# Attention with a routed mixture of experts: rotary halves swapped by transfers, experts two steps later, sends and loads rescheduled

### What does this kernel compute?

```
xn = layernorm(x)                                   # x: (8, 512, 128) float32
out = x + attention(xn) + experts(xn)

q, k, v = heads(xn @ W_Q.T), heads(xn @ W_K.T), heads(xn @ W_V.T)   # 16 heads of 8
q = q * cos + rotate_half(q) * sin                  # rotate_half: (x0, x1) -> (-x1, x0) in each pair
k = k * cos + rotate_half(k) * sin
attention = (softmax(q @ k.T / sqrt(8)) @ v) @ W_O.T

w, idx = top_k(softmax(xn @ Wg.T), 2); w = w / w.sum()              # 8 experts, hidden size 352
experts = sum over the two chosen e of w_e * W2[e] @ (silu(W1[e] @ xn) * (W3[e] @ xn))
```

### What does the change do?

For the batches after the first, q and k are each projected once (steps 7 and 11 in place of 10 to 12), and the products qrot and krot are gone. VectorE multiplies the same bank with cosine and with sine, one after the other, with a sign in the sine table. The weight columns are reordered so that the partner of a row is 32 rows away, and four transfers for each of q and k swap these blocks of 32 rows before GpSimd adds them. GpSimd splits q at step 8 and k at step 12, not both at 12. The experts stand behind step 5 of the last batch, the sends are spread differently over the steps, and the second sends wait for the first by halves. The loads of the results come at steps 6, 8 and 9, the stores and GpSimd's own combination at 12, VectorE's combinations one step later. ScalarE has one exponential of a column behind its last expert tile.

```diff
...
     (0, "A", "xnT", 2), (1, "A", "maxT", 1), (2, "A", "ctxT", -1), (2, "B", "v0", 2), (3, "A", "ctxnT", -1),
-    (4, "A", "out", -1), (4, "B", "v1", 2), (5, "A", "maxT", 2), (6, "A", "ctxT", 0), (9, "A", "maxT", 3),
-    (10, "A", "ctxT", 1), (10, "B", "q", 2), (11, "A", "qrot", 2), (11, "B", "k", 2), (12, "A", "krot", 2),
+    (4, "A", "out", -1), (4, "B", "v1", 2), (5, "A", "maxT", 2), (6, "A", "ctxT", 0), (7, "A", "q", 2), (8, "A", "qrot", 2), (9, "A", "maxT", 3),
+    (10, "A", "ctxT", 1), (11, "A", "k", 2), (12, "A", "krot", 2),
     (13, "A", "maxT", 4), (14, "A", "ctxT", 2),
...
     for _s in range(STEPS):
-        if (_b, _s) > (ROUTE + 1, ROUTED_AT - STEPS) and (_s < 12 or _b >= B - 2):
-            _m = min((2, 2, 2, 1)[_s % NT], 2 * TILES - _n)
+        if (_b, _s) > (ROUTE + 1, ROUTED_AT - STEPS):
+            _m = min(((2, 2, 2, 1) if _s < 8 or _b >= B - 2 else (0, 1, 1, 1))[_s % NT], 2 * TILES - _n)
             if _m > 0:
...
 assert _n == 2 * TILES
-EXPERTS_AT = 3
+EXPERTS_AT = 5
+RESULTS_AT = (6, 8)
 def active(b, use):
...
         return b == ROUTE
+    if kind in ("qrot", "krot"):
+        return b == -2
     return 0 <= b + rel < B
...
                                 (q_written, k_written)[qk], 16)
+            def turn_pairs(qk, b):
+                wait(sp, misc_emptied, use_no(b - 2, "qk"[qk], 2, 0) + 1)
+                sp.wait_ge((q_split, k_split)[qk], b)
+                for i in range(4):
+                    to, of = 32 * i, 32 * (i ^ 1)
+                    sp.dma_start(rest[to:to + 32, qk, :], rope_b[of:of + 32, qk, :]).then_inc(
+                        (q_turned, k_turned)[qk], 16)
             def load_first_stacks():
...
                     load_stacks(1, 0)
+                if (b, s) == (-1, 3) or s == 7 and 0 <= b < B - 2:
+                    turn_pairs(0, b + 2)
+                if (b, s) == (-1, 3) or s == 11 and 0 <= b < B - 2:
+                    turn_pairs(1, b + 2)
                 if s == 7 and 0 <= b + 1 < E:
...
                                          mrow[MTERMS * j:MTERMS * (j + 1), :]).then_inc(max_rows, 16)
-                if (b, s) == (B - 1, EXPERTS_AT + 1):
-                    load_results(range(0, B // 4))
-                if (b, s) == (B - 1, EXPERTS_AT + 3):
-                    load_results(range(B // 4, B // 2))
-                if (b, s) == (B - 1, 10):
+                if (b, s) == (B - 1, RESULTS_AT[0]):
+                    load_results(range(0, 1))
+                if (b, s) == (B - 1, RESULTS_AT[1]):
+                    load_results(range(1, 2))
+                if (b, s) == (B - 1, 9):
+                    load_results(range(2, 4))
+                if (b, s) == (B - 1, 12):
                     store_batches()
...
                 if (b, s) == (-1, 8):
-                    pe.wait_ge(misc_emptied, ORDER[(b, "krot", 2)] + 1)
+                    pe.wait_ge(misc_emptied, ORDER[(b, "k", 2)] + 1)
                     late_rows()
...
                 expert_loop(act, tile)
+                nc.scalar.activation(root[:, 0:1], var[:, 0:1], ACT.Exp)
             pipeline(act, step, experts)
...
                 for src, dst in ((wqT, wqr), (wkT, wkr)):
-                    s2, d2 = (a[:].rearrange("p (n two h) -> p n two h", two=2, h=PAIRS) for a in (src, dst))
-                    nc.vector.tensor_scalar(d2[:, :, 0, :], s2[:, :, 1, :], -1.0, None, ALU.mult)
-                    last = nc.vector.tensor_copy(d2[:, :, 1, :], s2[:, :, 0, :])
+                    s2, d2 = (a[:].rearrange("p (hh two m) -> p hh two m", hh=2, two=2) for a in (src, dst))
+                    for two in (0, 1):
+                        last = nc.vector.tensor_scalar(d2[:, :, two, :], s2[:, :, 1 - two, :], -1.0, None, ALU.mult)
                 last.then_inc(rot_made, 1)
...
                 else:
-                    if kind == "q" and b + rel >= 1:
-                        dve.wait_ge(k_split, at(b + rel, 1, d))
-                    dst = (rope_a if kind in "qk" else rope_b)[:, 0 if kind[0] == "q" else 1, :]
-                    nc.vector.tensor_tensor(dst, bank(b, kind), (cos_sb if kind in "qk" else sin_sb)[:],
-                                            ALU.mult).then_inc(misc_emptied, 1)
-                    if b == -2 and kind in ("qrot", "krot"):
-                        dve.wait_ge(misc_emptied, ORDER[(-2, kind, 2)] + 1)
-                        split(0 if kind == "qrot" else 1)
+                    if kind in "qk" and b + rel >= 1:
+                        dve.wait_ge((q_split, k_split)["qk".index(kind)], at(b + rel, 1, d))
+                    qk, filled = "qk".index(kind[0]), bank(b, kind)
+                    if b == -2:
+                        dst, table = (rope_a, cos_sb) if kind in "qk" else (rope_b, sin_sb)
+                        nc.vector.tensor_tensor(dst[:, qk, :], filled, table[:], ALU.mult).then_inc(misc_emptied, 1)
+                        if kind in ("qrot", "krot"):
+                            dve.wait_ge(misc_emptied, ORDER[(-2, kind, 2)] + 1)
+                            split(qk)
+                        return
+                    nc.vector.tensor_tensor(rope_a[:, qk, :], filled, cos_sb[:], ALU.mult)
+                    nc.vector.tensor_tensor(rope_b[:, qk, :], filled, sin_sb[:], ALU.mult).then_inc(misc_emptied, 1)
             def step(b, s, d):
...
                     weigh()
-                i = STEPS * (b - B + 1) + s - 2 * NT
+                i = STEPS * (b - B + 1) + s - 2 * NT - 1
                 if 0 <= i < len(DVE_COMBINES):
...
                 assert made[0] == CONSTANTS
+            def split_at(b):
+                return (9, 10) if b < 0 else (8, 12)
             M_LINKS, S_LINKS = 3, 4
...
                         tot += M_LINKS
-                    if (bb, ss) == (-1, 9) or ss == 12 and 2 <= bb + 2 < B:
-                        seq_at[("s", bb)] = tot
-                        tot += 2 * S_LINKS
+                    if ss in split_at(bb) and 1 <= bb + 2 < B:
+                        seq_at[("s", bb, ss)] = tot
+                        tot += S_LINKS
             PER = GROUPS * M_LINKS + 2 * S_LINKS
...
                 if s == 1 and 0 <= b + 1 < B:
-                    wait(pool, misc_emptied, use_no(b - 1, "krot" if b <= 0 else "v1", 2, d) + 1)
+                    wait(pool, misc_emptied, use_no(b - 1, {-1: "krot", 0: "k"}.get(b, "v1"), 2, d) + 1)
                     if b >= 1:
...
                     send(SENDS[(b, s)])
-                if s == (12 if b >= 0 else 9) and 1 <= b + 2 < B:
-                    base = seq_at[("s", b)]
-                    for qk, kind in ((0, "qrot"), (1, "krot")):
-                        wait(pool, (q_written, k_written)[qk], at(2 * len(RUNS) * 16 * (b + 2), 2 * len(RUNS) * 16, d))
-                        wait(pool, misc_emptied, use_no(b, "krot" if b == -1 else kind, 2, d) + 1)
-                        a, r = rope_a[:, qk, :], rest[:, qk, :]
-                        link(nc.gpsimd.tensor_tensor(a, a, rope_b[:, qk, :], ALU.add), base, 1, d)
-                        link(nc.gpsimd.tensor_copy(parts[:, qk, 0, :], a), base, 2, d)
-                        link(nc.gpsimd.tensor_tensor(r, a, parts[:, qk, 0, :], ALU.subtract), base, 3, d)
-                        link(nc.gpsimd.tensor_copy(parts[:, qk, 1, :], r), base, 4, d)
-                        nc.gpsimd.tensor_tensor(parts[:, qk, 2, :], r, parts[:, qk, 1, :], ALU.subtract).then_inc(
-                            (q_split, k_split)[qk], 1)
-                        base += S_LINKS
+                if s in split_at(b) and 1 <= b + 2 < B:
+                    base, qk = seq_at[("s", b, s)], split_at(b).index(s)
+                    wait(pool, (q_written, k_written)[qk], at(2 * len(RUNS) * 16 * (b + 2), 2 * len(RUNS) * 16, d))
+                    wait(pool, misc_emptied, use_no(b, "k" if b == -1 else "qk"[qk], 2, d) + 1)
+                    a, r = rope_a[:, qk, :], rest[:, qk, :]
+                    wait(pool, (q_turned, k_turned)[qk], at(4 * 16 * (b + 2), 4 * 16, d))
+                    link(nc.gpsimd.tensor_tensor(a, a, r, ALU.add), base, 1, d)
+                    link(nc.gpsimd.tensor_copy(parts[:, qk, 0, :], a), base, 2, d)
+                    link(nc.gpsimd.tensor_tensor(r, a, parts[:, qk, 0, :], ALU.subtract), base, 3, d)
+                    link(nc.gpsimd.tensor_copy(parts[:, qk, 1, :], r), base, 4, d)
+                    nc.gpsimd.tensor_tensor(parts[:, qk, 2, :], r, parts[:, qk, 1, :], ALU.subtract).then_inc(
+                        (q_split, k_split)[qk], 1)
                 if (b, s) == (-2, 12):
                     more_constants()
-                if (b, s) == (B - 1, EXPERTS_AT + 2):
+                if (b, s) == (B - 1, 12):
                     combine_some()
...
                         pool.wait_ge(late_made, 1)
-                    if n == TILES:
-                        pool.wait_ge(first_sent, 16 * TILES)
-                        nc.gpsimd.iota(rows[:, :, D].bitcast(I32), pattern=[[P, TILES]], base=TILES * P,
```

(19 more changed lines are left out.)

### What does the profiler show before the change?

One profiled execution on the slowest core, in us unless ns is written; L12 is line 12 of the kernel. 1 busy time (PEld: TensorE's weight loads), 2 busy tenths in 40 slices (PEclk: granted clock), 3 DMA queues, 4 the chain that ended last, 5 costly groups with the idle time before them and its releaser, 6 DMA issues.

```text
span 619.7 us, 14486 instructions
## 1 busy us (share of the span) xinstructions
PE 562.0 (91%) x4959; PEld 295.9 (48%) x4960; DVE 479.5 (77%) x872; ACT 417.6 (67%) x791; POOL 251.1 (41%) x399
## 2 busy tenths in 40 slices
PE   4569999999999998889999999997999999999885
PEld 2223332432332332233233333335999999999422
DVE  7998898798788889999988898996545445454684
ACT  2333878787886785677687788887666566665694
POOL 4261007006204400712686586763444444444420
PEclk9755999999999999999999999999999999999999
DMA  6454552760671465145047228312222222221582
GB/s 193 126 112 104 105 114 65 142 115 5 155 124 41 105 119 98 39 108 102 32 116 147 71 58 170 107 37 62 66 61 64 64 64 60 65 63 53 143 222 64
DMA packets 64045, 58.22 MB, mean 94 GB/s; under 512 B 7100, under 2 KB 59836, under 8 KB 62636
## 3 DMA queue, kind: packets, MB, share of 16 engines
q1 hardware_dynamic: 59672, 48.63, 35.1%
q0 software_dynamic: 4320, 8.89, 4.8%
HBM read 28.78 MB, written 28.32 MB: 92 GB/s over the span
## 4 chain that ended last, share of the span: by engine, by line
PE 63%; ACT 13%; DVE 13%; issue 5%; DMA 2%; SPq 1%; POOL 1%; ACTq 0%
PE ps L654 15%; PE ps L600 13%; PE ps L565 12%; ACT probs L734 10%; PE ps L666 8%; DVE negm L966 7%; PE ps L512 4%; PE ps L484 2%; PE ps L578 2%; ACT ctx_sb L790 1%; PE ps L649 1%; PE ps L508 1%; PE ps L479 1%; PE ps L491 1%; DMA q_st<-mrow 1%
## 5 line engine op out<-in xcount | busy, mean ns | idle before, releaser
L734 ACT ACTIVATE probs<-ps 128x512 f32<-128x512 f32 x512 | 279.7, 598 | 92.6 <-PE ps L565 88.1
L966 DVE TENSOR_REDUCE negm<-ps 128x2 f32<-128x1024 f32 x256 | 308.8, 1221 | 35.0 <-PE ps L578 27.3
L578 PE MATMUL ps<-k_st,q_st 48*128 48x512 bf16 x512 | 170.8, 402 | 7.7 <-DVE negm L966 7.7
L565 PE MATMUL ps<-q_st,k_st 51*128 51x512 bf16 x512 | 170.5, 388 | 6.7 <-DMA q_st<-mrow 0.9
L600 PE MATMUL ps<-probs,v_st 128*32 128x256 f32 x2048 | 164.3, 393 | 10.0 <-ACT ctx_sb L790 4.7
L654 PE MATMUL ps<-xn,probs 128*118 128x128 f32 x852 | 104.7, 272 | 0.0
L1308 POOL DMA_INDIRECT results<-v_stage,y_to x71 | 68.2, 960 | 86.8 <-DVE v_stage L1138 84.5
L565 PEld LDWEIGHTS ps<-q_st,k_st 51*128 51x128 bf16 x512 | 39.5, 93 | 128.8 <-ACT probs L734 94.2
L654 PEld LDWEIGHTS ps<-xn,probs 128*118 128x118 f32 x852 | 98.4, 182 | 0.0
L1145 DVE TENSOR_TENSOR parts<-rest,ps 118x384 f32<-118x384 f32 x71 | 39.3, 554 | 75.4 <-PE ps L654 68.6
L600 PEld LDWEIGHTS ps<-probs,v_st 128*32 128x32 f32 x2048 | 41.2, 108 | 90.3 <-issue 83.0
(11 more groups left out here) (153 smaller groups left out, 470.0 us busy)
## 6 DMA issues: line engine op xcount, KB each, us to landing
terms<-parts SPq DMA_DIRECT2D x32, 192.0 KB
q_st<-terms SPq DMA_DIRECT2D x14, 384.0 KB, 5.8
k_st<-terms SPq DMA_DIRECT2D x14, 384.0 KB, 9.4
slots<-blank SPq DMA_DIRECT2D x12, 387.0 KB, 6.9
xt<-slots SPq DMA_DIRECT2D x71, 64.5 KB, 1.8
terms<-parts SPq DMA_DIRECT2D x32, 128.0 KB
w_sb<-in_w SPq DMA_DIRECT2D x16, 176.0 KB
x_sb<-in_x SPq DMA_DIRECT2D x8, 256.0 KB, 4.8
```

Of the source, the lines that this page charges most:

```text
L565: nc.tensor.matmul(score_bank(b, s, j), k_st[par][own, h // 2, kb * P:(kb + 1) * P], q_st[par][own, h // 2, :], start=True, stop=True).the ...
L578: last = nc.tensor.matmul(ps_m[:, 2 * half + hh, :], q_st[mb][own, 2 * mg + pr, qb * P:(qb + 1) * P], k_st[mb][own, 2 * mg + pr, :], start ...
L734: nc.scalar.activation(probs[:, n % 8, :], score_bank(b, s, j), ACT.Exp, scale=float(HD) ** -0.5).then_inc(probs_made, 1)
L966: nc.vector.tensor_reduce(negm[:, g % 2, qb, 2 * pr:2 * pr + 2], ps_m[:, 2 * half:2 * half + 2, :], axis=AX.X, op=ALU.max, negate=True).th ...
```

### How long did it take before?

| what | value |
|---|---|
| three timed runs | 629.8, 622.67, 626.46 us; median 626.46 |
| the profiled execution's own time | 621.42 us |
| its span | 619.7 us |
| busy over the span: TensorE, VectorE, ScalarE, GpSimd | 562.0, 479.5, 417.6, 251.1 us |
| one stretch of attention, 150.50 to 197.00 us: TensorE, VectorE, ScalarE, GpSimd | 44.70, 40.11, 35.25, 10.10 us of 46.50 |
| L512, projections: matmul records (two for each product) | 16 for each of q, qrot, k, krot |
| L951, multiplications with cosine and sine | 32, median about 690 ns each |
| L1286, sends | 64, mean 972 ns |

### What was predicted before the run?

The prediction took TensorE and VectorE to bound the attention stage in turns. It summed gains of 4 (loop), 1.5 (expert entry), 1.2 (early exponential) and 0.5 us (row maxima), about 7 us, to forecast 619 us, range 610 to 628 us.

### What happened to the run time?

Change in run time: +0.71%.

The changed kernel takes 630.03 us (median of 19 runs, 628.43 to 635.87) against 626.88 us (median of 19 runs, 622.67 to 629.86) for the kernel before. The ratio is 1.0071, with a 95% interval of 1.0048 to 1.0094, so the kernel became slower: by 3.2 us from median to median, and by 3.0 to 5.9 us by the interval.

A forecast was written before the change was run, and what follows sets the result against it.

The forecast's parts named there:

- The swaps were said to have several steps of slack and to cost nothing: Attention stage: the swap transfers and GpSimd's adds have several steps of slack and should cost nothing at the end.
- Two more steps were said to hide most of TensorE's 2.45 us ahead of the experts: Entry to the experts: two more steps hide most of TensorE's 2.45 us idle before the first tile, gaining 1.5 us.
- Row maxima no longer behind the results: Behind the experts: row maxima of step 5 no longer queue behind the results' loads, gaining 0.5 us.
- The prediction's case for a slower time: Loop and tail: paired multiplications and later results cost 1 us per batch and 3 us, near 634 us; chance 0.12 (slower by over 1%).
- The other half of that rival: Loop: paired multiplications fall into steps without VectorE idle time, costing some 1 us for each of six batches; chance 0.12.
- The loop's 0.7 us for each batch: Attention loop: VectorE's idle of two uses per batch, 0.35 us each, is won; about 4 us over six batches.
- the premise that most of it comes back as VectorE's time: Attention loop: most of the 13.4 us of TensorE products removed returns as VectorE time, since VectorE keeps all its multiplications.
- The early exponential's 1.2 us: Behind the experts: an early exponential hides ScalarE's table load, 1.28 us that no multiplication fills, gaining 1.2 us.

### Why the prediction of 619 us, a range of 610 to 628 us and a faster kernel was wrong

**Main cause.** The rotation by swaps does win time: 1.64 us in a plain batch of the loop (51.25 to 49.61 us), and 8.0 and 9.8 us over the six batches against two traces of the kernel before. But the change put waits where no slack was, and together they cost more: in the traces 5.4 to 6.4 us at the start, 2.5 us at the entry to the experts, and 2.6 to 3.6 us at the end. The medians, 630.03 and 626.88 us, differ by 3.2 us; the span of after is 7.8 us longer than that of one trace of before (2.8 us of them are expert tiles at the lower clock) and 0.8 us shorter than that of the other. With the experts' place put back the kernel took 622.83 us (ratio to before 0.9966, where the change has 1.0071), and with the second batch rotated by products as well, 618.03 us (0.9904). So the rotation in the loop, with the new spread of the sends and the early exponential, makes the kernel 1% faster, and the place of the experts and the start turn that into 0.7% slower.

**The swaps were said to have several steps of slack and to cost nothing: the step that failed first.** That holds in the loop, where GpSimd waits for swaps for 24.3 us in all from 80 to 400 us, and no other engine waits for GpSimd. It fails at the start, which the prediction did not go through. There the same queue has just issued the first batch's transfers and the DMA engines are full: the four swaps of q, whose products were there by 30.52 us, had landed only at 40.42 us. GpSimd's ten operations begin at 40.59 us in place of 30.26, and they stand ahead of the split of the first row maxima. TensorE waited 5.21 us for that split, at the lower clock, and the first exponential came 5.4 to 6.4 us later. With the extra products back for this one batch it came at 54.37 us again, against 53.86 and 54.81 us before.

**Two more steps were said to hide most of TensorE's 2.45 us ahead of the experts, a gain of 1.5 us: wrong in sign.** The sum asked when the sends end and not what else the loading queue has to do. Step 5 issues four transfers of row maxima ahead of the first expert load; they wait for the maxima and then take 2.69 us, and the idle grew to 5.36 us. With these four issued behind the first loads the idle was 1.54 us and the kernel took 624.71 us, 5.3 us less from median to median. The granted clock fell to 0.50, that is 1.2 GHz, inside the idle stretch, and the first tile's twelve products took 2.77 us where they take 1.48 at full clock. The Trainium skill, in "TensorE: Matmul & The Clock Gate", section "Part 1: The HAM clock gate", says that the gate follows how busy TensorE has recently been; the trace agrees in that the fall comes while TensorE has no work. But a second trace of the kernel before has the lower clock at its first tiles too, around 2.48 us of idle, and with the loads first, behind 1.54 us of idle, the first tile's products took 2.79 us. Of what the loads in front gave back, 3.8 us in the traces are the shorter stretch to the first tile, and 1.2 us the shorter tiles.

**Row maxima no longer behind the results, a gain of 0.5 us: it came, but the later results cost more, and the sum had put that at nothing.** Steps 6 and 7 became 0.5 to 0.6 us shorter, and TensorE's wait for the maxima there (0.4 to 0.6 us) is gone. But step 6 to the end grew by 2.6 to 3.6 us. The prediction's case for a slower time had named this: the results, loaded later, hold up the combinations in the shorter tail, for 3 us. Loads issued behind the rows of step 9 land at 610.11 us, VectorE's combinations then run to 619.62 us, and TensorE waits 3.10 us for the last normalization. With all loads ahead of these rows the score products waited 4.92 us for the rows instead, and the kernel took 632.88 us. So neither of these two orders in the one queue fits the shorter tail; other orders were not run. With the old place of the experts the stretch from step 6 to the end took 35.62 us again, against 34.41 and 35.47 us before. The other half of that rival, that pairs of multiplications cost VectorE about 1 us for each batch, did not occur.

**The loop's 0.7 us for each batch: right that VectorE's waits go, too small.** The prediction counted two uses without their wait of 0.35 us. Measured were 1.64 us: VectorE's idle time fell by 1.22 us, as three of the four waits went, since VectorE is behind at q and finds the bank filled, and its busy time fell by 0.43 us, as the second multiplication of a pair starts 0.61 us after the first. Of the 2.24 us of TensorE's products that were taken away (two of 1.12 us), 73% came out as time, so the premise that most of it comes back as VectorE's time did not hold.

**The early exponential's 1.2 us: right that the load leaves the chain, wrong in size.** With the place put back the first exponential behind the experts comes 7.28 us after the last tile's transposition, not 8.56; but the step that follows is longer, and by step 6 the stretch from that transposition is 13.74 us against 14.06. The gain is 0.3 us.

**What stays open.** The rotation in the loop takes 8.0 to 9.8 us off by the traces, and the run that keeps it and undoes the two other parts gained 6.3 us over before. Its own trace has three stretches that are longer than in one trace of before: batch 6, which the rotation does not touch (47.30 us against 45.42 and 47.68), the expert tiles (145.53 us against 143.91 and 146.37) and step 6 to the end (36.02 us against 34.41 and 35.47); why was not tested. In batch 3 little or no gain shows (57.50 us against 57.17 and 57.90); TensorE's granted clock is at the lower level for 3.4 us of it, and why it falls there was not tested either.

### What carries over to other kernels?

A change that pays in a loop has to be followed through the prologue too: transfers that have slack in the loop may meet full DMA engines there, and GpSimd, which ran its operations in program order, passed the delay on to what stood behind. Before a stage is moved by some steps, list what the issuing queue has to issue at the new place; here four small transfers, 0.64 us each, and the wait for their data cost more than the two steps gained. Try such parts one at a time: in one kernel here a gain of 1% and two losses added up to a loss.

### What did the runs show of the hardware?

An issue of a swap of 64 KB kept the transfer queue busy for 0.59 us (median), and one of three rows of the maxima, 3 KB, for 0.64 us, so for these two the issue took about the same time at very different sizes. From issue to landing the swaps took 6.3 to 7.3 us where the DMA engines' share was 1.03, and 2.0 us in the loop where it was 0.27 (98 to 100 us). GpSimd's elementwise work slowed VectorE's work from on-chip memory to on-chip memory: with the second batch's splits moved behind the row maxima, four normalizations took 3.69 us beside it, 0.56 to 1.31 us each, and 1.10 us without, 0.34 us each. The Trainium skill, in "SBUF — State Buffer", section "SBUF: two separate sides", says that the two engines share a pair of ports as an exclusive lock, held for a whole instruction; the trace agrees, by these numbers. Reductions of row maxima from the accumulator banks were not slowed: thirteen of them, the last few beside the same GpSimd operations, took 1.22 us each.
